# The last stage of a fused block: routing coefficients spread over partitions by DMA

## The diff under test

The coefficients stay in f32 and are turned once by four transposes per group into a PSUM bank; ScalarE copies them to `coefT`, with experts on 16 partitions. For each chunk the sync engine's queue then issues two DMAs from SBUF to SBUF: each reads one row of `coefT` (512 tokens, 2 KB) and writes it to 64 partitions of a buffer in `coef`, of which there are eight. The split in three parts, the 0/1 matrix with its set-up, and the coefficient product of each chunk are gone. `inter` reads the coefficients from SBUF in place of PSUM. The down products run five chunks behind the gate and up products instead of three, and `inter` two chunks behind `prod`. Stores of the output are issued from the same queue between the spreads.

```diff
@@ -157,7 +157,7 @@
             attention_phases(nc, T, sb, for_attention, x_sb, ctx_sb, ctxT2, ident, identb, bnst, mv, rstd,
                              later, steps)
         for name, shape, dt in (("order_i", [P, E1], mybir.dt.int32), ("desc", [P, E1], F32),
-                                ("coefT", [P, B, P], BF16), ("spread", [P, EC, 2, FX], BF16)):
+                                ("coefT", [E1, B, P], F32)):
             later[name] = sb(name, shape, dt)
         with ExitStack() as for_mlstm:
             ahead = dict(
@@ -1770,17 +1770,10 @@
             pool.wait_ge(xq_ready, NT)
             nc.gpsimd.memset(ahead["rowW"][:], -1.0).then_inc(ahead["rows_set"], 1)
             nc.gpsimd.memset(ahead["rowX"][:], 1.0).then_inc(ahead["rows_set"], 1)
-            spread, order_i = later["spread"], later["order_i"]
+            order_i = later["order_i"]
             order.add(nc.gpsimd.iota(order_i[:], pattern=[[-1, E1]], base=E1, channel_multiplier=0))
-            order.add(nc.gpsimd.memset(spread[:], 0.0))
-            order.add(nc.gpsimd.memset(later["coefT"][:], 0.0))
             order.sync()
             nc.gpsimd.tensor_copy(later["desc"][:], order_i[:]).then_inc(later["moe_const"], 1)
-            for part in range(NSPLIT):
-                order.then(nc.gpsimd.affine_select(out=spread[:], in_=spread[:], compare_op=ALU.not_equal,
-                                                   fill=1.0, base=-E1 * part,
-                                                   pattern=[[-2, EC], [-1, 2], [0, FX]], channel_multiplier=1))
-            pool.sem_inc(later["moe_const"], 1)
 
         @block.scalar
         def _(act):
@@ -2386,10 +2379,11 @@
 
     TG = 4
     NT = B // TG
-    K3 = NSPLIT * E1
     RING = 4
     BANKS = 2
-    LAG = 3
+    LAG = 5
+    PROD_LAG = 2
+    SPREADS = 8
     SHARED_AT = 3
     PARTS = ((0, 0), (0, 1), (1, 0))
 
@@ -2398,7 +2392,7 @@
 
     w2 = later["moe_w2"]
     rw2 = later["rw2"]
-    desc, coefT, spread, const_ready = (later[k] for k in ("desc", "coefT", "spread", "moe_const"))
+    desc, coefT, const_ready = (later[k] for k in ("desc", "coefT", "moe_const"))
     xn = sb("xn4", [P, B, P], F32, scope)
     xT2 = sb("xTe2", [P, 2, B, P], F16, scope)
     prob = sb("prob4", [P, B, E1], F32, scope)
@@ -2406,7 +2400,7 @@
     key = sb("key", [P, B, E1], F32, scope)
     pick = sb("pick", [P, 2, B, E1], F32, scope)
     rest = sb("rest", [P, B, E1], F32, scope)
-    coef3 = sb("coef3", [P, B, NSPLIT, E1], BF16, scope)
+    coef = sb("coef", [P, SPREADS, TG * P], F32, scope)
     act_g = sb("act_g", [P, RING, TG * P], F32, scope)
     prod = sb("prod", [P, RING, TG * P], F32, scope)
     inter = sb("inter", [P, RING, TG * P], F32, scope)
@@ -2426,9 +2420,10 @@
         sem(n) for n in ("moe_xT_psum", "moe_xhi_ready", "moe_xlo_ready", "moe_r_psum",
                          "moe_shifted", "moe_exp_ready"))
     coef_ready, coef_psum, coefT_ready = sem("moe_coef_ready"), sem("moe_coef_psum"), sem("moe_coefT_ready")
+    coef_in = [sem(f"moe_coef_in{k}") for k in range(SPREADS)]
     sh_read, sh_made, sh_hi, sh_lo = (sem(n) for n in ("moe_sh_read", "moe_sh_made", "moe_sh_hi", "moe_sh_lo"))
-    gu_psum, g_ready, prod_ready, c_psum, inter_ready, hi_ready, lo_ready, down_done, y_ready, stored = (
-        sem(n) for n in ("moe_gu_psum", "moe_g_ready", "moe_prod_ready", "moe_c_psum", "moe_inter_ready",
+    gu_psum, g_ready, prod_ready, inter_ready, hi_ready, lo_ready, down_done, y_ready, stored = (
+        sem(n) for n in ("moe_gu_psum", "moe_g_ready", "moe_prod_ready", "moe_inter_ready",
                          "moe_hi_ready", "moe_lo_ready", "moe_down_done", "moe_y_ready", "moe_stored"))
 
     def turned(t):
@@ -2437,7 +2432,7 @@
 
     def coef_bank(t):
 
-        return flat(psY[1 - t % 2][:]).bitcast(BF16)[0:K3, TG * P * (t // 2):TG * P * (t // 2) + TG * P]
+        return (psC[1][0:E1], psC[0][0:E1], flat(psY[1][0:E1]), flat(psY[0][0:E1]))[t]
 
     def downs(n):
 
@@ -2450,10 +2445,27 @@
     with nc.Block() as block:
         @block.sync
         def _(sp):
-            for t in range(NT):
+            def store(t):
                 sp.wait_ge(y_ready, t + 1)
                 sp.dma_start(out[TG * t:TG * t + TG].rearrange("b s d -> s b d"),
                              x_sb[:, TG * t:TG * t + TG]).then_inc(stored, 16)
+
+            def spread(n):
+                t, e = divmod(n, EC)
+                if e == 0:
+                    sp.wait_ge(coefT_ready, t + 1)
+                after(sp, inter_ready, n - SPREADS + 1)
+                for a in range(2):
+                    row = coefT[2 * e + a:2 * e + a + 1, TG * t:TG * t + TG].rearrange("e b s -> e (b s)")
+                    sp.dma_start(coef[FX * a:FX * a + FX, n % SPREADS],
+                                 row.unsqueeze(1).to_broadcast([1, FX, TG * P])).then_inc(coef_in[n % SPREADS], 16)
+
+            for n in range(EC * NT):
+                spread(n)
+                if n >= SPREADS + LAG + EC and (n - SPREADS - LAG) % EC == 0:
+                    store((n - SPREADS - LAG) // EC - 1)
+            for t in range((EC * NT - 1 - SPREADS - LAG) // EC, NT):
+                store(t)
             sp.wait_ge(stored, 16 * NT)
 
         @block.gpsimd
@@ -2510,7 +2522,7 @@
 
             def coefT_out(t):
                 act.wait_ge(coef_psum, t + 1)
-                nc.scalar.copy(flat(coefT[0:K3, TG * t:TG * t + TG]), coef_bank(t)).then_inc(coefT_ready, 1)
+                nc.scalar.copy(flat(coefT[:, TG * t:TG * t + TG]), coef_bank(t)).then_inc(coefT_ready, 1)
 
             def gate(n):
                 act.wait_ge(gu_psum, NT + n + 1)
@@ -2529,19 +2541,19 @@
             for n in range(BANKS):
                 gate(n)
             coefT_out(0)
-            coefT_out(1)
             shared_high(0)
-            coefT_out(2)
-            coefT_out(3)
             for n in range(EC * NT):
                 t, e = divmod(n, EC)
                 if n >= BANKS:
                     gate(n)
-                if n:
-                    high(n - 1)
-                if t < NT - 1 and e == SHARED_AT + 2:
+                if BANKS <= n < BANKS + NT - 1:
+                    coefT_out(n - BANKS + 1)
+                if n > PROD_LAG:
+                    high(n - PROD_LAG - 1)
+                if t < NT - 1 and e == SHARED_AT + 4:
                     shared_high(t + 1)
-            high(EC * NT - 1)
+            for n in range(EC * NT - PROD_LAG - 1, EC * NT):
+                high(n)
 
         @block.vector
         def _(dve):
@@ -2565,7 +2577,7 @@
             order.then(v.tensor_tensor(rest[:], psR, over(best), ALU.subtract))
             dve.sem_inc(shifted, 1)
 
-            dve.wait_ge(const_ready, 2)
+            dve.wait_ge(const_ready, 1)
             for k in range(2):
                 if k:
                     order.then(v.scalar_tensor_tensor(out=key[:].rearrange("p b e -> p (b e)"),
@@ -2584,12 +2596,7 @@
             order.then(v.tensor_tensor(pick[:, 0], pick[:, 0], pick[:, 1], ALU.add))
             order.add(v.tensor_tensor(prob[:], prob[:], pick[:, 0], ALU.mult))
             order.then(v.reciprocal(best[:], best[:]))
-            order.then(v.tensor_tensor(prob[:], prob[:], over(best), ALU.mult))
-            for part in range(NSPLIT):
-                order.then(v.tensor_copy(coef3[:, :, part], prob[:]))
-                if part < NSPLIT - 1:
-                    order.then(v.tensor_tensor(prob[:], prob[:], coef3[:, :, part], ALU.subtract))
-            v.engine_nop().then_inc(coef_ready, 1)
+            v.tensor_tensor(prob[:], prob[:], over(best), ALU.mult).then_inc(coef_ready, 1)
 
             def residual(t):
                 dve.wait_ge(down_done, (EC + 1) * (t + 1))
@@ -2597,18 +2604,25 @@
                 v.scalar_tensor_tensor(out=xs, in0=flat(psY[t % 2][:]), scalar=W_UP ** -2, in1=xs,
                                        op0=ALU.mult, op1=ALU.add).then_inc(y_ready, 1)
 
+            def weighted(n):
+                dve.wait_ge(prod_ready, n + 1)
+                dve.wait_ge(coef_in[n % SPREADS], 32 * (n // SPREADS + 1))
+                after(dve, lo_ready, n - RING + 1)
+                v.tensor_tensor(inter[:, n % RING], prod[:, n % RING], coef[:, n % SPREADS],
+                                ALU.mult).then_inc(inter_ready, 1)
+
             for n in range(EC * NT):
                 t, e = divmod(n, EC)
                 dve.wait_ge(g_ready, n + 1)
+                after(dve, inter_ready, n - RING + 1)
                 v.tensor_tensor(prod[:, n % RING], act_g[:, n % RING], psU[n % BANKS][:],
                                 ALU.mult).then_inc(prod_ready, 1)
                 if t and e == LAG:
                     residual(t - 1)
-                dve.wait_ge(prod_ready, n + 1)
-                dve.wait_ge(c_psum, n + 1)
-                after(dve, lo_ready, n - RING + 1)
-                v.tensor_tensor(inter[:, n % RING], prod[:, n % RING], psC[n % BANKS][:],
```

(26 more changed lines are left out.)

## The program it belongs to

```python
def _L1_ffn_ref(x, router_w, gate_w, up_w, down_w, shared_gate_w, shared_up_w, shared_down_w):
    E, K, F_EXP, F_SHARED = (16, 2, 64, 128)
    ...
    shared_out = silu(x @ shared_gate_w) * (x @ shared_up_w) @ shared_down_w
    router_probs = softmax(x_flat @ router_w, axis=-1)
    topk_probs, topk_idx = top_k(router_probs, K)
    coeff = einsum('tk,tke->te', topk_probs, one_hot(topk_idx, E))
    def expert_step(acc, ws):
        g, u, d, c = ws
        inter = silu(x_flat @ g) * (x_flat @ u)
        return (acc + inter @ d * c[:, None], None)
    routed, _ = scan(expert_step, zeros((T, h)), (gate_w, up_w, down_w, coeff.T))
    return routed.reshape(b, s, h) + shared_out
...
x = x + _L1_ffn_ref(_layernorm(x, axis=-1), ...)
```

## Baseline

| | before |
|---|---|
| time, median of 3 runs | 509.53 us (508.51 to 509.95) |
| time of the profiled execution | 510.03 us |
| its span | 508.3 us |
| TensorE busy over the span | 417.8 us (82%) |
| VectorE busy over the span | 390.4 us (77%) |
| ScalarE busy over the span | 360.6 us (71%) |
| GpSimd busy over the span | 290.0 us (57%) |
| 446.5 to 498.5 us: TensorE, VectorE, ScalarE, GpSimd busy | 51.53, 33.33, 26.78, 32.72 us of 52.00 |
| the same stretch: granted TensorE clock, DMA share | 1.00, 0.06 |

### Profiler output for the unedited kernel

One profiled execution on the slowest core, in us unless ns is written; L12 is line 12 of the kernel. 1 busy time (PEld: TensorE's weight loads), 2 busy tenths in 40 slices (PEclk: granted clock), 3 DMA queues, 4 the chain that ended last, 5 costly groups with the idle time before them and its releaser, 6 DMA issues. The chain is left out here.

```text
span 508.3 us, 14939 instructions
## 1 busy us (share of the span) xinstructions
PE 417.8 (82%) x5703; PEld 317.2 (62%) x5715; DVE 390.4 (77%) x934; ACT 360.6 (71%) x677; POOL 290.0 (57%) x335
## 2 busy tenths in 40 slices
PE   6577879999999999999996664543999228999996
PEld 5447768889888888888985511431555123566664
DVE  7995877888889888888886698853677687666665
ACT  4984858989898989989965487653888435655553
POOL 2666587677675767774543073135998520766662
PEclk9758999999999999999999755755555557999999
DMA  8404300000000000000000250033000000000000
GB/s 209 132 0 98 88 3 1 3 3 4 1 0 0 3 3 0 0 1 3 4 1 1 35 95 0 1 82 59 1 3 1 2 0 2 1 1 23 22 21 23
DMA packets 19251, 11.83 MB, mean 23 GB/s; under 512 B 10064, under 2 KB 17128, under 8 KB 19192
## 3 DMA queue, kind: packets, MB, share of 16 engines
q1 hardware_dynamic: 18220, 10.07, 8.7%
q0 software_dynamic: 384, 0.60, 0.6%
q10 hardware_dynamic: 588, 0.36, 0.3%
HBM read 6.64 MB, written 1.05 MB: 15 GB/s over the span
## 5 line engine op out<-in xcount | busy, mean ns | idle before, releaser
L1131 POOL TENSOR_TENSOR gprob<-gprob 128x512 f16<-128x512 f32 x64 | 76.5, 1211 | 56.3 <-ACT gprob L1427 56.2
L2473 POOL TENSOR_TENSOR inter<-inter 128x512 f16<-128x512 f32 x30 | 34.7, 1158 | 23.7 <-ACT inter L2525 23.7
L1427 ACT CAST gprob<-gprob 128x512 f16<-128x512 f32 x64 | 38.0, 617 | 14.0 <-DVE gprob L1514 14.0
L1514 DVE SCALAR_TENSOR_TENSOR gprob<-psG,prob 128x512 f32<-128x512 f32 x64 | 41.1, 684 | 6.2 <-issue 3.7
L1506 DVE TENSOR_REDUCE negmax<-aux 128x4 bf16<-128x512 f32 x64 | 41.6, 683 | 3.0 <-PE aux L1239 2.3
L2211 POOL TENSOR_TENSOR cmat<-cmat 128x512 f16<-128x512 f32 x32 | 39.7, 1265 | 5.1 <-ACT cmat L2285 5.1
L2518 ACT ACTIVATE act_g<-psEG 128x512 f32<-128x512 f32 x32 | 19.1, 597 | 30.7 <-PE psEU L2640 30.2
L2603 DVE TENSOR_TENSOR prod<-act_g,psEU 128x512 f32<-128x512 f32 x32 | 22.0, 687 | 23.1 <-ACT act_g L2518 22.9
L1408 ACT ACTIVATE qT<-aux,biasT 128x128 f32<-128x128 f32 x124 | 35.4, 373 | 5.0 <-PE aux L1216 4.9
L1451 ACT ACTIVATE prob<-psS 128x512 f32<-128x512 f32 x64 | 34.9, 602 | 4.8 <-PE psS L1257 4.6
L1284 PE MATMUL psV<-vx,gprob 128*128 128x65 f16 x768 | 34.3, 195 | 4.5 <-issue 2.0
(11 more groups left out here) (368 smaller groups left out, 1193.9 us busy)
## 6 DMA issues: line engine op xcount, KB each, us to landing
kS<-ctxT SPq DMA_DIRECT2D x24, 64.0 KB, 2.3
out_dram<-x_sb SPq DMA_DIRECT2D x4, 256.0 KB, 2.4
qS<-qT SPq DMA_DIRECT2D x12, 64.0 KB, 3.0
raw<-in_L_xattn_Wq_dram SPq DMA_DIRECT2D x1, 512.0 KB, 10.7
raw<-in_L_xattn_Wk_dram SPq DMA_DIRECT2D x1, 512.0 KB, 8.3
raw<-in_L_xattn_Wv_dram SPq DMA_DIRECT2D x1, 512.0 KB, 6.9
raw<-in_L_xattn_Wo_dram SPq DMA_DIRECT2D x1, 512.0 KB, 6.5
w<-in_L_ffn_w_dram SPq DMA_DIRECT2D x2, 256.0 KB, 3.0
```

The source lines that it names most:

```text
L1131: nc.gpsimd.tensor_tensor(side(gprob2[:, pair, 1], z), side(gprob[:, pair], z), side(gprob2[:, pair, 0], z), ALU.subtract).then_inc(gplo_r ...
L1427: nc.scalar.copy(side(gprob2[:, pair, 0], z), side(gprob[:, pair], z)).then_inc(gphi_ready, 1)
L1514: v.scalar_tensor_tensor(out=side(gprob[:, pair], z), in0=psG[z][:], scalar=1e-6 * G_UP, in1=side(prob[:, pair], z), op0=ALU.max, op1=ALU. ...
L2473: nc.gpsimd.tensor_tensor(inter2[:, ring, 1], inter[:, ring], inter2[:, ring, 0], ALU.subtract).then_inc(lo_ready, 1)
```

## Timing with the edit

The edit cost 39.6% of the run time.

| | before | after |
|---|---|---|
| time, median of 4 runs | 509.74 us (508.51 to 510.32) | 711.39 us (709.16 to 714.27) |
| time of the profiled execution | 510.03 us | 714.27 us |
| its span | 508.3 us | 712.5 us |
| TensorE busy in 440 to 480 us | 39.63 of 40 us | 16.33 of 40 us |
| DMA share and GB/s in 440 to 480 us | 0.05, 15 | 0.89, 32 |

The ratio is 1.396 (95% interval 1.390 to 1.402): the kernel is 202 us slower. The chunk that took 2.18 us in the earlier trace rows now takes about 8.4 us, because its coefficients come at that pace.

What follows compares the result with a forecast made beforehand. TensorE set the pace before; the prediction expected the spread DMAs to bound the loop. Starting at about 434 us, 303 us for 32 chunks end at about 737; 8 us of tail and launch give 745 us, range 502 to 775 us.

Steps and rivals of the forecast that it cites:

- Source partitions set the rate: Spread DMAs: the rate seems to fall with the partitions touched; 111 GB/s for 16-partition copies, 262 for a 128-partition store.
- The size: Chunk loop: spread DMAs at 28 GB/s, 9.4 us per chunk in place of 2.18, 303 us for 32 chunks.
- two bounds: Spread DMAs, 8.4 MB: 76 us if two rows still gave 111 GB/s, some 600 us at 7 GB/s per partition.
- The port map: Source of the spread DMAs: 27.2 GB/s for all DMA traffic of one port, a chunk's two rows on one.
- Issue is no limit: Sync queue: issuing the 64 spread DMAs of 128 KB does not hold the kernel back.
- eight buffers only delay: Coefficient buffers of the chunk loop: eight of them only delay the slow pace of the DMAs.
- The other arm: Chunk loop: repeated-row reads not held back, 256 KB land within each 1.97 us chunk, 503 us; chance of faster 0.37.
- The term of 0.21 us per coefficient product: TensorE in the chunk loop: taking the coefficient product out of 32 chunks removes 6.7 us.
- the rest as even: Split's casts and subtractions removed, against full-precision transposes and first chunks waiting for a DMA: counted as even.
- The chances: Whole kernel against before: faster 0.37, within 0.3% 0.05, slower 0.58.

## Review

### Why the prediction was right in direction and near in size, and where it missed

The main cause of the 202 us: each of the 64 new DMAs reads one SBUF partition 64 times, and one partition, together with its neighbours, gives DMA engines no more than about 30 GB/s. 8.39 MB took 270 us. With the same DMAs reading 64 different partitions, the kernel took 507.0 us instead of 711.4.

- **Source partitions set the rate.** The prediction took from the landing times and rates of older DMAs that a transfer slows with the number of partitions it touches. The direction is right, and shown: by themselves, reads of one partition ran at 29 GB/s and reads of 64 at 201. The unit is wrong: not each partition has its own rate, but four neighbours share one. Four partitions gave 26 GB/s when they were 0 to 3 and 110 when they were 0, 4, 8 and 12. The prediction's evidence, 111 GB/s for copies out of 16 partitions, is matched by 107 GB/s for partitions 0 to 15, which are four such groups.
- **The size: 28 GB/s, so 303 us for the chunks and 745 us in all.** The loop ran at 31 GB/s and took 270 us; these 33 us are nearly the whole difference between 745 and 711 us. That it came so near is luck. (At 28 GB/s the 8.39 MB take 300 us, so 303 is a small slip.) The rate was the geometric middle of two bounds a factor of 16 apart, 7 GB/s (111 divided by 16 partitions) and 111, so it was 111 divided by four, and four happens to be the number of neighbours that share one rate. The bounds didn't agree with each other either: 600 us, named for the lower one, is what the two rows of a chunk give side by side, 14 GB/s. The middle of 14 and 111 is 39 GB/s, which makes 213 us for the chunks and 655 us in all. By themselves reads of one partition gave 29 GB/s. Why the kernel's were a little faster is open.
- **The port map.** The Trainium skill, page SBUF — State Buffer, section "Door 1: The DMA port swizzle", gives 27.2 GB/s per port and says which partitions share one. The runs agree: 26 GB/s for partitions 0 to 3, 110 for 0, 4, 8 and 12, and 52 for 0, 32, 64 and 96, which by the page's map are one port, four ports and two ports.
- **Issue is no limit, and eight buffers only delay.** The first holds: with the source spread over 64 partitions the same queue kept up with the chunks, at 0.6 us per issue. In the changed kernel an issue took 4.7 us (both medians), so there the queue itself was held up. The second was not tried by itself: the coefficients came at the slow pace from the first chunk on, and no run changed the number of buffers.
- **The other arm, 503 us if the coefficients come in time.** This step missed. With fast DMAs the kernel took 507.0 us, and its ratio to before (0.994 to 1.001) shows no sure gain. The term of 0.21 us per coefficient product is right: late in the loop a chunk took 1.96 us instead of 2.18. But the step took the rest as even, and it isn't. From the first gate product to the end the kernel with fast DMAs needed 82.9 us instead of 85.6, so of the 6.7 us only 2.7 were gained (0.8 us more came from an earlier start). `inter` now reads two tensors from SBUF while GpSimd also works on SBUF, which lengthened it from 0.69 to 1.20 us, and GpSimd's subtraction from 1.16 to 1.43. TensorE therefore waited 3.5 us for the halves of `inter` instead of 0.5: these 3.0 us are the greater part of the 4.0 that are lacking. With the second operand in PSUM it waited 1.6 us, and the time was 504.9 us. The intervals of the two kernels' ratios just touch (0.994), so the durations and waits are the firmer evidence. The Trainium skill, page SBUF — State Buffer, section "Who interferes with whom", has a rule for this: a VectorE instruction with two SBUF inputs contends with a GpSimd instruction that reads SBUF. The trace agrees: 1.65 us for such an instruction started beside a subtraction, 0.68 us with one operand in PSUM.
- **The tail.** From the start of the last up product to the end it took 12.0 us with fast DMAs instead of 8.6. So its start, 6.9 us earlier than before, is no gain of 6.9 us: 0.8 is the earlier start of the stage, and 1.3 us are down products of two more chunks, moved behind it by the longer lag. With the PSUM operand the tail is still 2.4 us longer, by the trace 1.3 us for these down products and about 1.1 for the wait for GpSimd's halves. No run changed the lags.
- **The chances.** The traces of before couldn't exclude fast reads, since no DMA there read only one or two partitions. A range from 502 to 775 us held the time by covering both cases, and told little beyond that.

### What to carry to other kernels

Before a DMA replaces a product as a broadcast, ask how many partitions it reads, and whether they are neighbours, not only how many bytes it moves or writes. A high DMA share at a low rate was the sign here (0.87 at 29 GB/s, against 0.87 at 201 when 64 partitions were read). In this case a row read again and again from DRAM flowed at 198 GB/s and one from an SBUF partition at 29. And when an operand moves from PSUM to SBUF, look at what GpSimd does at that time; the instruction's own duration in the trace shows the cost. A longer lag between stages leaves more work for the end: the start of the last product alone told of 6.9 us where 3.5 were gained.

### What the runs showed of the hardware

- Four neighbouring partitions (0 to 3) gave DMA engines 26 GB/s together, about the rate of one alone (29 to 30); every fourth partition gave 110 GB/s, every 32nd 52.
- DMAs that read partitions 0 and 64 in turn, each one partition 64 times, reached 48 GB/s against 29 for DMAs whose sources are partitions 0 to 7 one after the other. So two transfers of one queue partly overlapped; how they come to is open.
- Stores of 256 KB that were issued behind reads of one partition in the same queue landed in 12.2 us instead of 2.4, and in 2.5 behind reads of 64 partitions. Whether they wait for their turn in the queue or for the engines no run tells apart.
- A VectorE multiplication of two 128x512 f32 tensors in SBUF took up to 1.66 us beside a GpSimd subtraction, and 0.69 us by itself; with one operand in PSUM it took 0.68 us beside the same subtraction.
- A VectorE instruction of 128x16 f32 elements took 3.08 us instead of 0.17 beside a GpSimd fill of 128x4096 f32 elements, and ended with it.
